# Three steps moved in the sparse-attention search, and four matmuls without a reader in nine slots of each group

## The chip, the cores and the metric

The kernel runs on one core of one Trainium2 chip. The metric is the device time of one execution in microseconds (us); the median of three runs is compared. Five engines work side by side, each through its own queue in order: TensorE (PE in the profile; its weight loads are PEld), VectorE (DVE), ScalarE (ACT), GpSimd (POOL) and SyncE (SP, which issues the DMAs here). They wait for one another through semaphores.

## The reference

Two transformer layers with modulation, on 8 sequences of 512 tokens, width 128. The first has windowed attention and a mixture of experts, the second a sparse attention, then a dense attention and a second mixture. The change touches the sparse attention alone:

```
scores = jnp.einsum('bhqd,bhkd->bhqk', Q, K) / np.sqrt(d)      # 16 heads, d = 8, s = 512
k_keep = int(s * (1.0 - SPARSITY))                             # 51 of 512
vals, idx = jax.lax.top_k(scores, k_keep)
sparse = jnp.zeros((n, s), scores.dtype).at[rows, idx.reshape(n, k_keep)].set(vals.reshape(n, k_keep)).reshape(b, H, s, s)
attn = jax.nn.softmax(sparse, axis=-1)                         # what is not kept counts as a score of 0
out = jnp.einsum('bhqk,bhkd->bhqd', attn, V)
```

For each row of 512 scores the kernel needs the value of the 51st largest, as a threshold.

## The kernel before

`search_attention` goes over 32 groups: 8 sequences by 4 quads of heads. A group is 16 tiles of 128 rows by 512 scores (4 heads by 4 blocks of tokens). A group is under way for several steps: while the scores of group g are made, the thresholds of an earlier group are closed and the softmax of a still earlier one runs. So each turn of the loop holds work of four groups. It is cut into 16 slots, and each engine has its own list of work by slot; the order on an engine is the order of that list.

In a turn, per slot:

- PE makes up to two tiles of scores (`cb`, L1253), a product `g_p` (L1272) that tells which scores lie under the threshold, and two products into `h_p` (L1281, L1282). In slots 0, 3, 8 and 12 it makes eight products with the values into `u_p` (L1238 in fp32, L1241 in bf16).
- DVE finishes a tile of an earlier group (`eight`, MAX8, L1397), copies a tile of new scores (`copy`, L1383) and turns `g_p` into `drop` (`masks`, L1465). `g_p` of the next slot waits for this `drop`.
- ACT counts in three passes of `Sign` (`tally`, L1333, L1337) how many scores of a row lie above a trial threshold, and makes the exponential of `h_p` (L1353). `h_p` has one buffer, so PE waits for this exponential.
- POOL updates the trial thresholds between the passes (`update`, `choose`) and multiplies scores by the sign (`under`, L1088).

Rows whose count is still too far off get one extra tile ("the extra tile"): at slot `MASK_AT` = 10 PE spreads a selection into `db` (L1292), DVE multiplies it by the queries (`extra`, L1451), POOL adds four parts (`join`), PE makes the scores in slot `SCORE_AT` = 12 (L1299), DVE copies them (L1456), ACT counts them in slot 14 (L1358), and POOL closes (`close`, L1169 to L1183). Its result `fail` feeds a small matmul at slot 0 of the next turn (L1259), which DVE reads as flags (L1491, L1492) and on which it branches.

After slot 12 DVE runs a chain of twelve small operations that turns counts and extremes into thresholds (L1514 to L1544). Only then comes the `drop` of slot 13, for which `g_p` of slot 14 waits. PE in slot 13 waits for the copied scores (`s_vcp`), then transposes results into `db`.

`db` has two banks of 512 columns. They carry, in turn, the flags, two transposed results, a transposed statistic, and in slots 10 to 12 the extra tile.

Of the kernel before, what the change touches and what calls it, by code (L numbers as in the profile page):

```python
# [11 lines left out]
P = 128  # L12
B = 8
S = 512
TB = S // P
# [258 lines left out]
def wait(eng, sem, value):  # L274


    if not (isinstance(value, int) and value <= 0):
        eng.wait_ge(sem, value)
# [565 lines left out]
def search_attention(nc, m, a):  # L844
# [13 lines left out]
    with ExitStack() as c:  # L858
# [80 lines left out]
        TOPS = 7 + 6 + 4  # L939
        N = B * QUADS  # L940
        LAG = 1
        HALF = 64 + ROWS
        OLD, NEW = 42, 11

# [31 lines left out]
        def released(eng, g, u):  # L976
            before, k = half(g, u)
            wait(eng, s_df[k], before + 1)
# [30 lines left out]
        with nc.Block() as blk:  # L1009
# [51 lines left out]
            def _(pool):  # L1061
# [4 lines left out]
                def emit(g, r, batch):  # L1066
# [118 lines left out]
                    def unders(js, back):  # L1185
                        if finals(g) if back == 2 else counts(g):
                            for j in js:
                                under(j, back)
# [21 lines left out]
                    unders((3, 4, 5), 1)  # L1210
                    if scores(g):
                        update(g, new, 0, 1)
                    unders((6, 7), 1)
                    if counts(g):
                        close()
                    have = (OLD if counts(g) else 0) + (NEW if scores(g) else 0) - (isinstance(g, int) and g == 0)
                    assert n[0] == have, (n[0], have)

# [6 lines left out]
            def _(pe):  # L1225
# [3 lines left out]
                def emit(g, r, batch):  # L1229
# [16 lines left out]
                    for s in range(SLOTS):  # L1246
# [54 lines left out]
                            mm.then_inc(s_vu, 1)  # L1301
                        if s == 13 and counts(g):
                            wait(pe, s_vcp, g)
                        if s == 13 and ends(g):
                            for k in range(2):
                                o = to(pe, g, f"F{k}")
                                wait(pe, s_u, 2 * (g - 3))
                                for t in range(TB):
                                    mm = pe.transpose(o[:, t * P:(t + 1) * P], u_sb[:, k, t * P:(t + 1) * P], m.ident[:, :])
                                mm.then_inc(s_du, 1)  # L1310
# [58 lines left out]
            def _(dve):  # L1369
# [76 lines left out]

                def extra(g, r, s):

                    if s == MASK_AT and counts(g):
                        wait(dve, s_mu, g)  # L1450
                        dve.tensor_tensor(q_sel[0:HALF, :, :, :].rearrange("p a t n -> p a (t n)"), db[0:HALF, :, :],  # L1451
                                          score_q[0:HALF, (r - 1) % 2, :, :], ALU.mult).then_inc(s_qm, 1)
                    if s == SCORE_AT and counts(g):
                        wait(dve, s_vu, g)
                        wait(dve, s_vk, g - 1)
                        dve.tensor_copy(score_v[:, :], db[:, 0, :]).then_inc(s_vcp, 1)  # L1456
# [10 lines left out]
                def emit(g, r, batch):  # L1467
                    q = r % 2
                    masks(g, 0)
                    if not finals(g):  # L1470
                        tile = 0
                        for s in range(1, 13):
                            for _ in range(FINALS[s] if scores(g) else 0):
                                copy(g, q, tile)
                                tile += 1
                            if s == SUMS_AT and ends(g):
                                sums(g)
                            masks(g, s)
                            extra(g, r, s)
                    if finals(g):  # L1480
                        n = [0]

                        def did(ins):
                            n[0] += 1
                            ins.then_inc(s_sel, 1)

                        def wait_own():
                            wait(dve, s_sel, 11 * (g - 2) + n[0])

                        o = used(dve, g, "flag")  # L1490
                        dve.tensor_copy(flags[:, 1:], o[0:1, 0:TILES]).then_inc(s_flag, 1)  # L1491
                        dve.tensor_reduce(flags[:, 0:1], o[0:1, 0:TILES], AX.X, ALU.max).then_inc(freed(g, "flag"), 1)  # L1492
                        released(dve, g, "flag")
                        wait_own()
                        for k in range(2):
                            wait(dve, s_cf[k], TILES // 2 * (g - 1))
                        at = (r - 2) % QUADS * TILES
                        did(dve.tensor_tensor(largest[:, :], rmax[:, q, :], m.mean[:, batch(2), at:at + TILES], ALU.add))
                        wait_own()
                        wait(dve, s_flag, g - 1)  # L1500
                        wait(dve, s_cfin, g - 1)
                        carry()
                        wait(dve, s_vk, g - 1)
                        carry()
                        dve.max(ext[:, q, TILES, 1:9], score_v[:, :]).then_inc(s_fin, 1)
                        any_flag = dve.value_load(flags[0:1, 0:1], min_val=0, max_val=2 * P)
                        with dve.If(any_flag > 0):
                            middle(g, r, batch, True)
                        with dve.Else():
                            middle(g, r, batch, False)  # L1510

                        wait(dve, s_fin, (TILES + 1) * (g - 1))
                        wait(dve, s_top, TOPS * TILES * (g - 1))
                        did(dve.tensor_tensor(pick[:, 0, :, :], ranks[:, :].unsqueeze(1).to_broadcast([P, TILES + 1, 9]),  # L1514
                                              count[:, q, :].unsqueeze(2).to_broadcast([P, TILES + 1, 9]), ALU.add))
                        wait_own()
                        did(dve.scalar_tensor_tensor(pick[:, 1, :, :], pick[:, 0, :, :], KEEP - 0.25, ext[:, q, :, :], ALU.is_gt, ALU.mult))
                        wait_own()
                        did(dve.scalar_tensor_tensor(pick[:, 2, :, :], pick[:, 0, :, :], KEEP + 1.25, pick[:, 1, :, :], ALU.is_lt, ALU.mult))
                        wait_own()  # L1520
                        did(dve.tensor_reduce(thr[:, :], pick[:, 2, :, :], AX.X, ALU.add))
                        wait_own()
                        did(dve.tensor_tensor(thr_plain[:, :], thr[:, 0:TILES], plain[:, q, :], ALU.mult))
                        wait_own()
                        did(dve.scalar_tensor_tensor(thr_all[:, :], solved[:, q, :], thr[:, TILES:], thr_plain[:, :], ALU.mult, ALU.add))
                        wait_own()
                        st, sr = stat[:, q, :, :, :], stat_rest[:, :, :, :]
                        wait(dve, s_fl, g - 3)
                        dve.tensor_scalar(stat[:, q, :, :, 0].rearrange("p t i -> p i t"), thr_all[:, :].rearrange("p (i t) -> p i t", t=TB),
                                          -0.5, None, ALU.mult).then_inc(s_sel, 1)  # L1530
                        dve.tensor_scalar(stat[:, q, :, :, 1].rearrange("p t i -> p i t"), largest[:, :].rearrange("p (i t) -> p i t", t=TB),
                                          0.0, -1.0, ALU.max, ALU.mult).then_inc(s_sel, 1)
                        n[0] += 2
                        wait_own()
                        if not isinstance(g, int) or g >= 3:
                            wait(dve, s_du, use(g - 1, "T") + 1)
                        pt = [stat_part[:, :, :, :, k] for k in range(3)]
                        did(dve.tensor_copy(pt[0], st))
                        wait_own()
                        did(dve.tensor_tensor(sr, st, pt[0], ALU.subtract))  # L1540
                        wait_own()
                        dve.tensor_copy(pt[1], sr).then_inc(s_split2, 1)
                        wait(dve, s_split2, g - 1)
                        dve.tensor_tensor(pt[2], sr, pt[1], ALU.subtract).then_inc(s_sp, 1)  # L1544
                    masks(g, 13)
                    if ends(g):
                        finish(g, r, batch)
                    masks(g, 14)
                    masks(g, 15)
                    if finals(g):  # L1550
                        o = used(dve, g, "T").bitcast(BF16)
                        wait(dve, s_st[q], 64 * alike(r, batch, 2))
                        dve.tensor_copy(statT[:, q, :], o[0:QUAD * STAT, 0:S]).then_inc(freed(g, "T"), 1)
# [740 lines left out]
```

## Time and profile before

| | us |
|---|---|
| median of three runs | 3815.55 |
| lowest and highest | 3810.49 and 3817.56 |
| the profiled execution | 3819.33 |
| its span, first to last instruction | 3817.1 |

The search takes the stretch from about 1100 to 2990 us of the span. The flags of successive groups are mostly about 56 us apart. In the views below a granted clock of 0.50 is TensorE's lower level (1.2 GHz) and 1.00 its upper one (2.4 GHz); figures between them are stretches with some of both. "Idle" in square brackets is the time for which an engine stood still ahead of an instruction, and the name after the arrow is what ended it.

### The profile page before, as it was taken

The numbers are of one execution on the slowest core, as the hardware profiler recorded it, in microseconds if no ns is written. First come the engines' busy times: TensorE is split into PE (matmuls) and PEld (weight loads), VectorE is DVE, ScalarE is ACT, GpSimd is POOL, SyncE is SP. The second block draws the span as 40 slices with busy tenths as digits, with TensorE's granted clock in tenths as the row PEclk, the third lists the DMA queues.
The fourth block names the chain that finished last, engine by engine and source line by source line (L and its number), as shares of the span: only waits on it lengthen the run. The fifth ranks groups of instructions, "written<-read, shape, count | busy, mean of one in ns | idle before, by whom it ended". The sixth has DMA issues, their size and how long they took to land. (4 is left out here: it accounts for less than half of the span.)

```text
span 3817.1 us, 66863 instructions
## 1 busy us (share of the span) xinstructions
PE 2846.4 (75%) x16288; PEld 1172.6 (31%) x16367; DVE 2335.1 (61%) x5178; ACT 2119.1 (56%) x4614; POOL 1159.9 (30%) x2620
## 2 busy tenths in 40 slices
PE   6888887997724766777767777777777746898877
PEld 4665665775401111111111111111111421222234
DVE  3544553334526677777777777777776426767745
ACT  2434333333357776777778777777773233656620
POOL 0000000001027555666656666565664010000000
PEclk8878888998755555555655555555555756979998
DMA  1000000000730000100100100100100062111100
GB/s 55 2 2 2 2 2 23 1 0 26 240 92 20 27 26 21 30 20 27 30 21 26 31 20 26 31 26 21 30 18 20 1 185 83 43 41 48 43 12 22
DMA packets 132834, 133.53 MB, mean 35 GB/s; under 512 B 16872, under 2 KB 115464, under 8 KB 132432
## 3 DMA queue, kind: packets, MB, share of 16 engines
q1 hardware_dynamic: 132432, 129.49, 11.6%
q14 instruction: 312, 2.56, 0.2%
q8 instruction: 90, 1.47, 0.2%
HBM read 73.73 MB, written 54.53 MB: 34 GB/s over the span
## 5 line engine op out<-in xcount | busy, mean ns | idle before, releaser
L1333 ACT ACTIVATE se_junk<-se_score,se_nt 128x512 bf16<-128x512 f32 x1024 | 725.5, 713 | 75.7 <-DVE se_score L1383 52.8
L1088 POOL TENSOR_TENSOR se_work<-se_side,se_score 128x512 f32<-128x512 bf16 x512 | 588.2, 1163 | 261.6 <-DVE se_ext L1397 218.6
L1353 ACT ACTIVATE se_w<-se_h_p 128x512 f32<-128x512 f32 x512 | 301.6, 589 | 463.6 <-PE se_h_p L1282 462.8
L1272 PE MATMUL se_g_p<-se_stack_q,se_stack_k 54*128 54x512 bf16 x512 | 295.3, 577 | 316.2 <-DVE se_drop L1465 312.0
L1465 DVE TENSOR_SCALAR se_drop<-se_g_p 128x512 bf16<-128x512 f32 x512 | 351.8, 687 | 163.1 <-PE se_g_p L1272 157.4
L1383 DVE TENSOR_SCALAR_CACHE_REDUCE se_score<-se_cb 128x512 f32<-128x512 f32 x512 | 346.3, 678 | 110.1 <-PE se_cb L1253 102.3
L1783 DVE TENSOR_REDUCE dn_stat<-dn_s_p 128x1 f32<-128x512 f32 x512 | 324.6, 684 | 140.2 <-PE dn_s_p L1725 136.7
L1397 DVE MAX8 se_ext<-se_work 128x8 f32<-128x512 f32 x512 | 350.9, 687 | 88.5 <-issue 88.5
L1337 ACT ACTIVATE se_side<-se_score,se_level 128x512 bf16<-128x512 f32 x512 | 362.5, 713 | 5.7 <-POOL se_level L1110 4.4
L1253 PE MATMUL se_cb<-se_score_k,se_score_q 48*128 48x512 bf16 x512 | 284.7, 591 | 85.4 <-DVE se_score L1383 52.7
L1763 ACT ACTIVATE dn_e<-dn_h_p 128x1024 f32<-128x1024 f32 x256 | 252.8, 1023 | 153.9 <-PE dn_h_p L1716 150.4
L1282 PE MATMUL se_h_p<-se_stack_q,se_stack_k 54*128 54x512 bf16 x512 | 291.3, 569 | 47.1 <-issue 27.0
L1281 PE MATMUL se_h_p<-se_drop,se_neg_i 128*128 128x512 bf16 x433 | 249.3, 576 | 46.7 <-ACT se_w L1353 46.3
L1725 PE MATMUL dn_s_p<-dn_stack_k,dn_stack_q 48*128 48x512 bf16 x512 | 199.0, 427 | 91.0 <-DVE dn_stat L1783 54.1
L1238 PE MATMUL se_u_p<-se_w,se_vq 128*32 128x512 f32 x1024 | 245.5, 1052 | 0.7 <-ACT se_w L1353 0.7
L1272 PEld LDWEIGHTS se_g_p<-se_stack_q,se_stack_k 54*128 54x128 bf16 x512 | 53.6, 105 | 544.7 <-DVE se_drop L1465 457.4
L1951 POOL COPY li_hs<-h2T 128x512 f32<-128x512 f32 (+1 forms) x8 | 4.9, 622 | 645.6 <-POOLq L2203 549.5
L1333 ACT ACTIVATION_READ_ACCUMULATOR se_junk<-se_score,se_nt 128x1 f32 x1024 | 196.9, 192 | 0.0
L1704 PE MATMUL dn_u_p<-dn_e,dn_vq 128*32 128x512 f32 x1024 | 149.9, 660 | 7.2 <-ACT dn_e L1763 7.1
L1281 PEld LDWEIGHTS se_h_p<-se_drop,se_neg_i 128*128 128x128 bf16 x512 | 53.1, 104 | 312.9 <-issue 159.6
L2045 ACT ACTIVATE ge_act<-ge_up_p 128x1024 f32<-128x1024 f32 x64 | 65.5, 1024 | 147.3 <-PE ge_up_p L2001 147.2
L2143 DVE SCALAR_TENSOR_TENSOR ge_acc<-ge_out_p,ge_share,ge_acc 128x128 f32<-128x128 f32 x224 | 64.7, 344 | 117.0 <-PE ge_out_p L2014 117.0
(346 smaller groups left out, 4906.1 us busy)
## 6 DMA issues: line engine op xcount, KB each, us to landing
parts<-ps_part SPq DMA_DIRECT2D x144, 128.0 KB, 2.3
se_stack_k<-parts SPq DMA_DIRECT2D x128, 96.0 KB, 2.6
parts<-pd_part SPq DMA_DIRECT2D x96, 128.0 KB, 2.4
v_store<-ps_v SPq DMA_DIRECT2D x8, 1024.0 KB, 4.5
se_vq<-v_store SPq DMA_DIRECT2D x32, 256.0 KB, 2.6
v_store<-pd_v SPq DMA_DIRECT2D x8, 1024.0 KB, 4.9
dn_vq<-v_store SPq DMA_DIRECT2D x32, 256.0 KB, 2.6
se_score_q<-parts SPq DMA_DIRECT2D x64, 96.0 KB, 2.3
```

Of the source, the lines that this page charges most:

```text
L1088: pool.tensor_tensor(work[:, j % 8, :], side[:, j, :], score[:, (r - back) % 2, j, :], ALU.mult).then_inc(s_wk, 1)
L1253: pe.matmul(cb[:, tile % 2, :], score_q[rows_of(i), r % 2, i // 2, t * P:(t + 1) * P], score_k[rows_of(i), r % 2, i // 2, :], start=True, ...
L1272: pe.matmul(g_p[:, :], stack_k[rows_of(i, STAT), q, SIDE_MASK, i // 2, at], stack_q[rows_of(i, STAT), q, i // 2, :], start=True, stop=True ...
L1281: pe.matmul(h_p[:, :], neg_i[:, :], drop[:, ch % 2, i, :], start=True, stop=False)
L1282: pe.matmul(h_p[:, :], stack_k[rows_of(i, STAT), q, SIDE_EXP, i // 2, at], stack_q[rows_of(i, STAT), q, i // 2, :], start=False, stop=True ...
L1333: act.activation(junk[:, n % 2, :], score[:, p, col, :], ACT.Sign, bias=nt[:, p, col:col + 1], accum_out=cs[:, p, rnd, col:col + 1]).then_ ...
L1337: act.activation(side[:, col, :], score[:, p, col, :], ACT.Sign, bias=level[:, p, col:col + 1], scale=-1.0, accum_out=cs[:, p, rnd, col:co ...
L1353: act.activation(w[:, ch % 2, i, :], h_p[:, :], ACT.Exp).then_inc(s_exp, 1)
L1383: dve.tensor_scalar(score[:, p, j, :], cb[:, j % 2, :], 1.0, LOW, ALU.mult, ALU.max, accum_out=rmax[:, p, j:j + 1]).then_inc(s_cf[j % 2], 1)
L1397: dve.max(ext[:, q, j, 1:9], work[:, j % 8, :]).then_inc(s_fin, 1)
L1465: dve.tensor_scalar(drop[:, ch % 2, i, :], g_p[:, :], 0.0, None, ALU.is_lt).then_inc(s_mk, 1)
L1783: dve.tensor_reduce(stat[:, r % 2, t, i:i + 1], s_p[:, n % 2, :], AX.X, ALU.max, negate=True).then_inc(s_max[n % 2], 1)
```

## The change

There are four edits in `search_attention`.

1. On POOL, `close` stands ahead of the products `under(6)` and `under(7)` of the new group and no longer behind them.
2. On DVE, the multiplication by the queries (L1451) moves from the end of slot 10 to the end of slot 11. PE's matmuls for it stay in slot 10.
3. On DVE, the copy of the extra scores (L1456) moves from the end of slot 12 into the threshold chain, behind the reduction `thr` (L1521). PE's matmuls for it stay in slot 12.
4. On PE, at the end of slots 1 to 9 of each group with `finals`, four matmuls of 128 rows by 512 columns are added: the bf16 identity as weights, the identity four times side by side as moving operand, into bank 1 of `db`. Nobody reads them. Ahead of the first PE waits until DVE has read the flags.

```
+        BUSY, BUSY_AT = 4, range(1, 10)
...
-                    unders((6, 7), 1)
                     if counts(g):
                         close()
+                    unders((6, 7), 1)
...
+                        if finals(g) and s in BUSY_AT:
+                            if s == BUSY_AT[0]:
+                                released(pe, g, "flag")
+                            for _ in range(BUSY):
+                                pe.matmul(db[:, 1, :], m.ident_b[:, :], m.ident_b[:, :].unsqueeze(1).to_broadcast([P, TB, P]),
+                                          start=True, stop=True)
...
-                    if s == MASK_AT and counts(g):
+                    if s == MASK_AT + 1 and counts(g):
                         wait(dve, s_mu, g)
...
-                    if s == SCORE_AT and counts(g):
+                def keep_extra(g):
+
+                    if counts(g):
                         wait(dve, s_vu, g)
                         wait(dve, s_vk, g - 1)
                         dve.tensor_copy(score_v[:, :], db[:, 0, :]).then_inc(s_vcp, 1)
...
                             extra(g, r, s)
+                        keep_extra(g)
...
                         did(dve.tensor_reduce(thr[:, :], pick[:, 2, :, :], AX.X, ALU.add))
+                        keep_extra(g)
                         wait_own()
```

## Rows read from the trace of the kernel before

**Rows 1.** The page's first line.
```profile
span 3817.1 us, 66863 instructions
```

**Rows 2.** Windows, slots 0, 1-3, 4-8, 9-12, 13-15: length, busy PE/PEld/DVE/ACT/POOL, clock, DMA share, GB/s.
```profile
1775.09:1779.60 4.51, 4.51 (x21) 0.94 (x21) 1.71 (x5) 4.30 (x13) 2.46 (x8) 0.50 0.03 7
1779.60:1789.89 10.29, 8.36 (x26) 1.54 (x25) 7.39 (x16) 5.71 (x17) 6.05 (x11) 0.50 0.24 64
1789.89:1804.93 15.04, 12.26 (x34) 2.29 (x34) 11.59 (x27) 15.04 (x41) 9.01 (x21) 0.50 0.06 23
1804.93:1818.18 13.25, 11.90 (x38) 2.69 (x38) 10.32 (x22) 11.09 (x30) 10.65 (x27) 0.50 0.00 1
1818.18:1831.04 12.86, 6.20 (x22) 2.11 (x22) 9.86 (x24) 7.10 (x19) 6.60 (x19) 0.63 0.10 31
```

**Rows 3.** Groups by line: count, busy us, mean ns, idle before, its releasers.
```profile
L1353 ACT ACTIVATE se_w<-se_h_p 128x512 f32<-128x512 f32 x512 | 301.6, 589 | 463.6 <-PE se_h_p L1282 462.8
L1451 DVE TENSOR_TENSOR se_q_sel<-se_db,se_score_q 112x1024 bf16<-112x1024 f32 x32 | 39.2, 1225 | 51.6 <-PE se_db L1292 51.4
L1456 DVE COPY se_score_v<-se_db 128x512 f32<-128x512 f32 x32 | 22.1, 692 | 65.4 <-PE se_db L1299 65.4
```

**Rows 4.** Timeline of DVE, slots 10 to 13 of that group: start, us, instruction.
```profile
1810.23 1.22 DVE L1451 TENSOR_TENSOR se_q_sel<-se_db,se_score_q 112x1024 bf16<-112x1024 f32 x1 [1.01 <-PE se_db L1292]
...
1818.29 0.69 DVE L1456 COPY se_score_v<-se_db 128x512 f32<-128x512 f32 x1 [2.03 <-PE se_db L1299]
1818.89 0.59 DVE L1514 TENSOR_TENSOR se_pick<-se_ranks,se_count 128x153 f32<-128x153 f32 x1
...
1821.58 1.17 DVE L1540 TENSOR_TENSOR se_stat_rest<-se_stat,se_stat_part 128x32 f32<-128x32 f32 x1
1822.78 1.08 DVE L1542 CAST se_stat_part<-se_stat_rest 128x32 bf16<-128x32 f32 x1
```

**Rows 5.** Timeline of DVE: the same chain's ends where POOL has nothing left.
```profile
2936.05 0.31 DVE L1514 TENSOR_TENSOR se_pick<-se_ranks,se_count 128x153 f32<-128x153 f32 x1
...
2938.92 0.21 DVE L1544 TENSOR_TENSOR se_stat_part<-se_stat_rest,se_stat_part 128x32 bf16<-128x32 f32 x1
```

**Rows 6.** Timelines of POOL, then DVE: products under (6), (7), and the first group's chain.
```profile
1821.54 2.27 POOL L1088 TENSOR_TENSOR se_work<-se_side,se_score 128x512 f32<-128x512 bf16 x2
...
1183.38 1.32 DVE L1517 SCALAR_TENSOR_TENSOR se_pick<-se_pick,se_ext 128x153 f32<-128x153 f32 x1
1184.73 1.16 DVE L1519 SCALAR_TENSOR_TENSOR se_pick<-se_pick 128x153 f32<-128x153 f32 x1
```

**Rows 7.** Timeline of POOL: the first instruction of close.
```profile
1772.21 0.19 POOL L1169 TENSOR_SCALAR se_err_v<-se_cs_v 128x1 f32<-128x1 f32 x1 [4.59 <-ACT se_side_v L1358]
```

**Rows 8.** Timelines of PE and ACT in slot 3: the value products, the exponential.
```profile
1785.70 1.93 PE L1238 MATMUL se_u_p<-se_w,se_vq 128*32 128x512 f32 x8
...
1789.71 0.60 ACT L1353 ACTIVATE se_w<-se_h_p 128x512 f32<-128x512 f32 x1 [1.97 <-PE se_h_p L1282]
```

**Rows 9.** Windows around changes of the granted clock (columns as in rows 2).
```profile
1886.80:1890.50 3.70, 3.70 (x19) 0.78 (x19) 1.71 (x5) 3.50 (x11) 2.45 (x8) 0.50 0.03 9
1890.50:1893.90 3.40, 1.47 (x11) 0.30 (x5) 0.59 (x1) 2.79 (x9) 0.00 (x0) 1.00 0.15 43
1893.90:1900.80 6.90, 5.54 (x19) 1.06 (x19) 5.68 (x15) 3.51 (x11) 4.93 (x11) 0.51 0.22 67
...
1760.80:1764.20 3.40, 2.63 (x17) 1.25 (x13) 2.61 (x5) 2.58 (x8) 2.99 (x6) 1.00 0.30 88
1764.20:1767.60 3.40, 0.00 (x0) 0.00 (x0) 3.02 (x7) 0.95 (x4) 2.92 (x5) 1.00 0.09 30
```

**Rows 10.** Timeline of PE: two 512-column matmuls at each level; transposes at the upper.
```profile
1817.21 1.03 PE L1299 MATMUL se_db<-se_score_k,se_q_sel 112*128 112x512 bf16 x2
...
1535.74 0.60 PE L1299 MATMUL se_db<-se_score_k,se_q_sel 112*128 112x512 bf16 x2
...
1762.34 1.09 PE L1309 MATMUL se_db<-ident,se_u_sb 128*128 128x128 f32 x8
```

## The prediction, made before the changed kernel ran

> **What bounds the kernel now.** The page's first line and the run's own time come first: the span is 3817.1 us [rows 1], the execution 3819.33, so 2.2 us lie around the span; the execution is 3.8 us (0.1%) above the median of 3815.55. Second, one group cut into five stretches [rows 2]. In 55.95 us PE is busy 43.2, DVE 40.9, ACT 43.2, POOL 34.8: no engine is full. In slots 4 to 8 ACT is (15.04 of 15.04). In slots 1 to 3 and 13 to 15 it is not (5.7 of 10.3, 7.1 of 12.9). Third, what ACT waits for, by line: 462.8 us, 14.5 per group, for PE's `h_p` [rows 3]. `h_p` needs `drop`, and a `drop` is one link in DVE's queue. So the turn is a loop through DVE's queue in slots 9 to 13, one exponential, `close`, the flags, DVE's branch, and then PE's queue in slots 1 to 3. Time taken out of any link is taken off every group, until ACT's 43.2 us a group fill the turn. Fourth, the granted clock: 0.50 in four of the five stretches [rows 2].
>
> **Moving the copy (edit 3).** DVE stands 2.03 us in slot 12 until PE has made the extra scores [rows 4]; over 32 groups 65.4 us, 2.04 each [rows 3]. Behind the waiting copy stand the threshold chain, the `drop` of slot 13 and PE's next product. Four chain operations (about 1.3 us) now run in that stall; with the copy's old place the chain also starts about 2.6 us earlier, so PE has some 3.9 us less than now from chain start to copy, against scores that end 0.1 us before the copy starts today. They end earlier too, since PE's slot 12 no longer follows a DVE held up in slot 10. I take the whole stall, -2.0 us; if PE is just as late as now, DVE saves only what it does meanwhile, -1.3. The copy's own 0.69 us stays on the chain. PE's transposes wait for it in slot 13, but the next `g_p` waits for the `drop` behind the chain anyway, which covers them; without that cover they would cost their length. ACT's count of the extra scores comes after the exponential of slot 14, later still. SP's loads for the next group wait for PE's product, not for the copy.
>
> **Moving the multiplication (edit 2).** DVE stands 1.01 us in slot 10 [rows 4], 1.6 on average with a few long ones [rows 3]. What is queued next there is a copy of scores whose matmul stands behind the same eight matmuls on PE. Most of the stall therefore turns into a wait for those scores: I take -0.1, between 0 and -1.6. POOL's `join` starts about 1.7 us later and PE's extra product still has the value products of slot 12 (1.93 us for their fp32 half in slot 3 [rows 8]) ahead of it.
>
> **Moving close (edit 1).** `close` does not wait for the two products: POOL stands idle 4.59 us until ACT's count is there [rows 7]. The gain is elsewhere. The chain takes 3.08 us from start to end where POOL has nothing to do (2936.05 to 2939.13) [rows 5], and 5.2 in the group shown, where L1514 takes 0.59 instead of 0.31, L1540 1.17 and L1542 1.08 [rows 4], just while POOL's products 6 and 7 run (1821.54, 2.27 us) [rows 6]. So DVE is blocked by them, some 1.8 us per group. The edit takes these off the chain. But the earlier chain now meets products 3 to 5. In the first group three products lie on it, and two of its operations took 1.32 and 1.16 [rows 6], some 1.9 us more than free. I take 0.4 us gained, between -1.8 and +0.5. The products now run behind `close`, where DVE's small operations around the flags may be held up: I take +0.3, at most one product, 1.15. The next threshold update on POOL comes 2.3 us later and has about that much in hand before ACT needs it.
>
> Shifts together: -2.0 - 0.1 - 0.4 + 0.3 = -2.2 us per group, between -4 and -0.5; over 32 groups **-70 us**.
>
> **The four matmuls (edit 4).** A pair of 512 columns takes 1.03 us at the lower level and 0.60 at the upper [rows 10]. Ends overlap, so for four I take 1.9 and 1.05, a little under two pairs. Nine slots are 36 matmuls a group: 17 us at the lower level, 9.5 at the upper. PE's idle time in slots 1 to 8 is 10.29 - 8.36 + 15.04 - 12.26 = 4.7 us [rows 2]. At the lower level 12 us would not fit. At the upper level PE's own 20.6 us shrink by the ratio 0.60 to 1.03 to 12, and 8.4 are added in eight slots: 20.4 of 25.3, which fits. So the clock decides.
>
> After slot 0, in which PE is busy 3.70 of 3.70 us with the value products in it, the clock rises to 1.00; PE then has 1.47 us of work in 3.40, waiting for DVE, and it falls back [rows 9]. That is the pattern in 18 of the 31 groups; in six more it rises in slot 3. The added matmuls stand just where it now falls. Another stretch at 1.00, with 2.63 us busy, was followed by a further one at 1.00 [rows 9]. With 1.05 us per slot added in slots of about 2.6 to 3 us, I expect the clock to be held from slot 1 to slot 9.
>
> What that gives: ACT waits 1.97 us for `h_p` in slot 3 [rows 8], behind four score matmuls and value products. At the upper level value products (about 2.3 us to 1.3), three other products and two scores save some 2.5 us, and the added ones take 1.05 back: -1.5. In slots 4 to 8 ACT is full, and nothing moves; DVE has its work too. In slots 8 and 9 the shorter value products against 1.05 leave -0.6, and faster matmuls in slot 10 -0.4. So -2.5 us in the 18 groups of 31. In the rest the added matmuls of slot 2 still run at the lower level, ahead of slot 3's value products: +1.9, less 0.9 won back in slots 8 to 10, +1.0. Mean (18 x -2.5 + 13 x 1.0) / 31 = -1.0, **-31 us**; bounds -2.5 per group (all held) and +11 (none: 17 added against some 6 idle in slots 1 to 9, 4.7 and the 1.35 of slots 9 to 12).
>
> A row against a rule: eight transposes, matmuls against the identity, took 1.09 us at the upper level [rows 10], inside the stretch of 2.63 us after which the clock was kept; without them it holds 1.54, near the 1.47 after which it fell [rows 9]. In the Trainium skill, "TensorE: Matmul & The Clock Gate", Part 4 (PE-mode transpose), the full clock is said not to engage for transpose mode, which does not count as busy in the same way. By that rule, if it held for these identity matmuls, the clock would not be held, and the sum would be that of the slower rival below; the rows speak against it.
>
> **Sum.** 3819.3 - 70 - 31 = 3718 on the profiled execution; less 3.8 for the median, **3715**.
>
> **Rivals.**
> - *Late rise* (0.17): the clock rises mostly in slots 3 or 4, the added matmuls give back what they win, and only part of the shifts is left: 3745 to 3795. For it: 13 of 31 groups do not rise early today.
> - *Held further* (0.13): all groups rise early, and products 3 to 5 hardly touch the chain: -2.5 and -3 per group, 3640 to 3685. For it: PE is denser from slot 0 on.
> - *Not held, slower* (0.13): matmuls of the identity don't hold the clock. Then it is +11 per group less 2.2: +282 us, about 4095; if half of the groups are so, (11 - 2.5) / 2 - 2.2 = +2.05, about 3880. It decides from about 35 groups in a hundred at the lower level: 0.35 x 11 - 0.65 x 2.5 is 2.2, the gain of the shifts. Against it: the transposes above.
> - *Nothing moves* (0.05): POOL's later products and the waits on scores take the place of both stalls, and the added work is hidden.
>
> **Chances.** Forecast 0.52, its own range 3680 to 3745. A measurement of this kernel can tell about 0.2% (7.6 us) from no change. Faster: 0.52 + 0.17 + 0.13 = 0.82; same 0.05; slower 0.13. The range 3640 to 3795 leaves out the slower rival and no change, 0.18.
>
> **What would show it.** Right: L1456 without a wait for PE, the chain short at L1540 and L1542, a granted clock near 1.00 in slots 1 to 9 and 0.50 in 13 to 15, the wait of L1353 down from 462.8 to about 370 us, flags some 53 us apart. Wrong: clock 0.50 in slots 4 to 8 with PE full and ACT waiting there; L1517 to L1538 at over 1 us, beside POOL's products 3 to 5; L1498 slowed behind the flags; DVE waiting for scores in slots 1 to 9.

## Result and profile after

| | before | after |
|---|---|---|
| median, side by side on one chip (us) | 3814.07 | 3795.95 |
| runs, lowest to highest | 10, 3809.15 to 3826.00 | 10, 3777.86 to 3807.86 |
| the profiled execution, and its span | 3819.33, 3817.1 | 3797.01, 3795.2 |

The ratio is 0.9944, 95% interval [0.9924, 0.9965]: 13 to 29 us faster, 18 by the medians, where 100 were forecast. Both halves of the forecast are in question, and the profile shows where to look. First the five stretches of one group again (before: [rows 2]; same slots, same columns).

```profile
1771.36:1775.66 4.30, 4.30 (x19) 0.80 (x17) 2.71 (x5) 4.30 (x12) 3.84 (x7) 0.50 0.02 6
1775.66:1789.20 13.54, 11.62 (x39) 2.54 (x37) 7.49 (x16) 6.78 (x18) 7.04 (x16) 0.71 0.20 56
1789.20:1802.75 13.55, 12.28 (x55) 3.54 (x54) 11.72 (x25) 12.71 (x36) 7.73 (x16) 1.00 0.06 20
1802.75:1814.44 11.69, 10.00 (x43) 2.64 (x42) 11.43 (x26) 10.96 (x30) 8.96 (x25) 0.85 0.00 1
1814.44:1825.68 11.24, 5.36 (x22) 2.08 (x22) 9.02 (x20) 8.14 (x23) 7.19 (x21) 0.80 0.12 36
```

The group takes 54.3 us where it took 55.9. Slots 4 to 8 run at 1.00 and are 1.5 us shorter, 9 to 12 and 13 to 15 are 1.6 us shorter each; but slots 1 to 3 are **3.3 us longer**, at a granted clock of 0.71. There the gain goes. The timeline of PE in slots 1 to 3 (start, us, instruction, idle before):

```profile
1776.77 0.39 PE L1283 MATMUL se_h_p<-se_stack_q,se_stack_k 54*128 54x512 bf16 x1
1777.09 1.04 PE L1309 MATMUL se_db<-ident_b 128*128 128x512 bf16 x4
1778.06 0.39 PE L1254 MATMUL se_cb<-se_score_k,se_score_q 48*128 48x512 bf16 x1
1780.37 0.60 PE L1273 MATMUL se_g_p<-se_stack_q,se_stack_k 54*128 54x512 bf16 x1 [1.92 <-DVE se_drop L1474]
1780.90 0.61 PE L1282 MATMUL se_h_p<-se_drop,se_neg_i 128*128 128x512 bf16 x1
1781.44 0.61 PE L1283 MATMUL se_h_p<-se_stack_q,se_stack_k 54*128 54x512 bf16 x1
1781.98 1.89 PE L1309 MATMUL se_db<-ident_b 128*128 128x512 bf16 x4
1783.80 1.03 PE L1254 MATMUL se_cb<-se_score_k,se_score_q 48*128 48x512 bf16 x2
1784.77 1.93 PE L1239 MATMUL se_u_p<-se_w,se_vq 128*32 128x512 f32 x8
```

The clock has risen by 1776.77 (0.39 us for a matmul that took 0.61). Then PE stands 1.92 us for DVE's `drop`, and behind that pause the matmuls are at the lower level again, up to the end of the value products: the added four take 1.89 instead of 1.04, the value products 1.93.

A slot is taken here to begin with its `g_p`, so the pause is the end of slot 1. Of the 29 groups from about 1250 us on, the clock had risen in slot 1 in 16. In 13 of them a pause of 1.83 us or more followed, and the granted clock of slot 2 was 0.68 or less; in the other three the pause was at most 1.34 us, and slot 2 ran at 1.00. In the remaining 13 groups the clock had not risen by then. Why the `drop` is late is in DVE's timeline, just ahead of it:

```profile
1772.61 0.15 DVE L1501 CAST se_flags<-se_db 1x16 int32<-1x16 f32 x1
1772.69 0.15 DVE L1502 TENSOR_REDUCE se_flags<-se_db 1x1 int32<-1x16 f32 x1
1773.23 1.17 DVE L1508 TENSOR_TENSOR se_largest<-se_rmax,mean 128x16 f32<-128x16 f32 x1 [0.39 <-DVE se_flags L1502]
1774.69 0.69 DVE L1515 MAX8 se_ext<-se_score_v 128x8 f32<-128x512 f32 x1 [0.28 <-DVE se_largest L1508]
1778.41 0.70 DVE L1404 MAX8 se_ext<-se_work 128x8 f32<-128x512 f32 x1 [3.03 <-issue]
```

and in POOL's:

```profile
1772.09 2.29 POOL L1089 TENSOR_TENSOR se_work<-se_side,se_score 128x512 f32<-128x512 bf16 x2
```

The addition `largest` on 16 columns takes 1.17 us, while POOL's products 6 and 7 run. They stand there since edit 1 put them behind `close`. This is no single case; the view of that source line (minimum, median and maximum ns of 32):

```profile
L1508 DVE TENSOR_TENSOR se_largest<-se_rmax,mean x32: 175/1168/1180, 1153.3 to 2898.3; 128x16 f32<-128x16 f32 x32
```

Before, the median was 176 ns:

```profile
L1498 DVE TENSOR_TENSOR se_largest<-se_rmax,mean x32: 174/176/424, 1149.0 to 2908.4; 128x16 f32<-128x16 f32 x32
```

Everything behind it on DVE, the branch, the first `eight` and the `drop` that PE waits for, is 1.0 us later.

The shifts themselves did what they say. The groups by line (busy us, mean ns, idle before; [rows 3] are the same lines before):

```profile
L1458 DVE TENSOR_TENSOR se_q_sel<-se_db,se_score_q 112x1024 bf16<-112x1024 f32 x32 | 38.9, 1215 | 0.0
L1465 DVE COPY se_score_v<-se_db 128x512 f32<-128x512 f32 x32 | 22.0, 689 | 8.7 <-PE se_db L1300 7.4
L1390 DVE TENSOR_SCALAR_CACHE_REDUCE se_score<-se_cb 128x512 f32<-128x512 f32 x512 | 347.7, 681 | 175.1 <-PE se_cb L1254 163.1 <-DVEq L1442 3.2 <-DVE se_count L1429 2.3
L1360 ACT ACTIVATE se_w<-se_h_p 128x512 f32<-128x512 f32 x512 | 300.7, 587 | 391.0 <-PE se_h_p L1283 390.6
```

The copy's stall fell from 65.4 us to 8.7, the multiplication's from 51.6 to 0.0; DVE's wait for new scores (L1390, before L1383) rose from 102.3 us to 163.1, and ACT's for `h_p` fell from 462.8 to 390.6. The line of the scores before:

```profile
L1383 DVE TENSOR_SCALAR_CACHE_REDUCE se_score<-se_cb 128x512 f32<-128x512 f32 x512 | 346.3, 678 | 110.1 <-PE se_cb L1253 102.3 <-DVEq L1435 3.1 <-DVE se_count L1422 2.0
```

### The profile page after: what moved, and what is told of

Same layout as the page of the kernel before. It is cut to its first block and busy times, and to the rows that moved or that the text cites. A ratio compares the mean times of both kernels' runs of the same rounds, so it can differ in the third digit from the quotient of the medians.

```text
span 3795.2 us, 69267 instructions
## 1 busy us (share of the span) xinstructions
PE 2957.2 (78%) x17519; PEld 1250.9 (33%) x17519; DVE 2369.5 (62%) x5178; ACT 2116.8 (56%) x4614; POOL 1164.1 (31%) x2620
## 3 DMA queue, kind: packets, MB, share of 16 engines
q8 instruction: 126, 2.06, 0.2%
## 5 line engine op out<-in xcount | busy, mean ns | idle before, releaser
L1340 ACT ACTIVATE se_junk<-se_score,se_nt 128x512 bf16<-128x512 f32 x1024 | 725.4, 712 | 134.4 <-POOL se_nt L1105 60.5
L1360 ACT ACTIVATE se_w<-se_h_p 128x512 f32<-128x512 f32 x512 | 300.7, 587 | 391.0 <-PE se_h_p L1283 390.6
L1390 DVE TENSOR_SCALAR_CACHE_REDUCE se_score<-se_cb 128x512 f32<-128x512 f32 x512 | 347.7, 681 | 175.1 <-PE se_cb L1254 163.1
L1273 PE MATMUL se_g_p<-se_stack_q,se_stack_k 54*128 54x512 bf16 x512 | 234.1, 457 | 248.6 <-DVE se_drop L1474 246.2
L1404 DVE MAX8 se_ext<-se_work 128x8 f32<-128x512 f32 x512 | 351.0, 687 | 95.3 <-issue 95.3
L1309 PE MATMUL se_db<-ident_b 128*128 128x512 bf16 x1152 | 352.2, 435 | 0.0
L1282 PE MATMUL se_h_p<-se_drop,se_neg_i 128*128 128x512 bf16 x512 | 238.2, 465 | 37.9 <-ACT se_w L1360 37.7
L1254 PE MATMUL se_cb<-se_score_k,se_score_q 48*128 48x512 bf16 x512 | 212.0, 454 | 59.5 <-DMA se_score_k<-parts 32.1
L1283 PE MATMUL se_h_p<-se_stack_q,se_stack_k 54*128 54x512 bf16 x512 | 237.4, 464 | 0.0
L1239 PE MATMUL se_u_p<-se_w,se_vq 128*32 128x512 f32 x1024 | 212.5, 917 | 0.7 <-ACT se_w L1360 0.7
L1309 PEld LDWEIGHTS se_db<-ident_b 128*128 128x128 bf16 x1152 | 97.1, 105 | 179.7 <-issue 126.2
```

The lines of the kernel that those rows point to most:

```text
L1273: pe.matmul(g_p[:, :], stack_k[rows_of(i, STAT), q, SIDE_MASK, i // 2, at], stack_q[rows_of(i, STAT), q, i // 2, :], start=True, stop=True ...
L1282: pe.matmul(h_p[:, :], neg_i[:, :], drop[:, ch % 2, i, :], start=True, stop=False)
L1309: pe.matmul(db[:, 1, :], m.ident_b[:, :], m.ident_b[:, :].unsqueeze(1).to_broadcast([P, TB, P]), start=True, stop=True)
L1340: act.activation(junk[:, n % 2, :], score[:, p, col, :], ACT.Sign, bias=nt[:, p, col:col + 1], accum_out=cs[:, p, rnd, col:col + 1]).then_ ...
L1360: act.activation(w[:, ch % 2, i, :], h_p[:, :], ACT.Exp).then_inc(s_exp, 1)
L1390: dve.tensor_scalar(score[:, p, j, :], cb[:, j % 2, :], 1.0, LOW, ALU.mult, ALU.max, accum_out=rmax[:, p, j:j + 1]).then_inc(s_cf[j % 2], 1)
```

## The experiments

Each time is the median beside the kernel before on the same chip, with the ratio and its 95% interval. "Held" counts groups of the trace whose slots 2 and 3 both ran at a granted clock over 0.95, of the same 29 groups, by windows. It was 1 before and 2 after. It is the count of one profiled execution, which need not lie near the median: 3748.30 us against 3760.05 with the close back, 3827.48 against 3803.17 with `largest` first. The expectations call theories by letters: A, the shifts gave little; B, they gave what was forecast and the matmuls took it back; D, added instructions cost at the loop's edges (the loop's body holds four groups); F, products 6 and 7 behind `close` delay `largest`, PE's pause in slot 1 gets longer, and the clock falls there; G, the move of `close` is a gain by itself.

### The halves of the change

Four kernels. Shifts without matmuls, in the changed kernel:

```
-        BUSY, BUSY_AT = 4, range(1, 10)
+        BUSY, BUSY_AT = 0, range(1, 10)
```

> The changed kernel with the number of added matmuls set to 0, so the three shifts alone. Theory A (the shifts give little, because GpSimd's products 3 to 5 now lie on the threshold chain and 6 and 7 on the flags): about 0.6 us per group, 3795 us, between 3780 and 3808. Theory B (the shifts give what was forecast and the matmuls take most of it back): 70 us, 3745, between 3730 and 3765. Under A the chain from drop 12 to drop 13 is 6 to 6.5 us long against 7.9 before, and the first operation behind the flags takes over 1 us in nearly all groups.

Matmuls without shifts: the kernel before with the lines at the end of PE's slots 1 to 9 (and their constants) added.

> The kernel before with the added matmuls alone, in slots 1 to 9. Theory A (what slots 4 to 11 win at the upper clock is lost in slots 1 to 3, where the matmuls run at the lower one): 3814 us, between 3795 and 3830. Theory B: 50 us slower, 3865, between 3845 and 3885. Under both the granted clock is 1.00 in slots 4 to 9 of most groups and mostly 0.50 in slots 1 to 3.

Matmuls from slot 4 on (`BUSY_AT = range(4, 10)`), 24 a group instead of 36:

> The changed kernel with the added matmuls in slots 4 to 9 alone. Theory A: slots 1 to 3 give back the 2.9 us per group that they lost, while the clock rises a little later: 3735 us, between 3710 and 3765. Theory C (without the matmuls of slots 1 to 3 the clock rises so late or so seldom that the others run at the lower level): 3800 or slower.

As many matmuls, but of 16 columns:

```
-   pe.matmul(db[:, 1, :], m.ident_b[:, :], m.ident_b[:, :].unsqueeze(1).to_broadcast([P, TB, P]), ...
+   pe.matmul(db[:, 1, 0:16], m.ident_b[:, :], m.ident_b[:, 0:16], ...
```

> The changed kernel with as many added matmuls and weight loads, but 16 columns each instead of 512 (16 columns of the identity). It leaves out most of TensorE's added time and keeps the count of instructions. Theory D (the longer list of instructions costs at each turn of the loop of four groups, seen as idle engines that wait for nothing the profile shows): about 15 us above the shifts alone. If the count costs nothing: the time of the shifts alone, within 6 us. In both the clock falls back to about 0.57 in the search.

| | us | ratio | held |
|---|---|---|---|
| shifts alone | 3784.91 | 0.9927 [0.9897, 0.9956] | 0 |
| matmuls alone | 3791.07 | 0.9951 [0.9929, 0.9973] | 11 |
| matmuls from slot 4 | 3780.31 | 0.9922 [0.9891, 0.9953] | 0 |
| thin matmuls | 3808.52 | 1.0002 [0.9975, 1.0029] | 0 |

The shifts alone are worth 17 to 39 us, not 70: A is nearer than B. The matmuls alone are a gain of 10 to 27 us and hold the clock in 11 groups; on top of the shifts they give nothing (0.9944 against 0.9927). So the two halves hinder each other. The time of the matmuls alone lies under the ranges of both theories, and neither had the clock held in slots 2 and 3. With the matmuls from slot 4 on, the ratio is that of the shifts alone, between what the two theories gave: the clock at 1.00 in slots 4 to 9 is worth no more than its matmuls cost.

The thin matmuls cost 0.75% (about 29 us, 13 to 44) against the shifts alone. In the view of PE's waits (us in total, times, longest), a wait that no other engine ends stands ahead of the flags' matmul. Thin matmuls:

```profile
PE se_db L1260 <- issue: 13.6, 5, 2.8
```

And in the page's table of DMA queues (packets, MB, share) more goes through the instruction queue q8, thin matmuls again:

```profile
q8 instruction: 144, 2.36, 0.3%
```

The shifts alone show no such wait and 88 packets, the 24 matmuls a group neither (90 packets). With 36 a group all kernels have both. The changed kernel's wait of PE:

```profile
PE se_db L1260 <- issue: 9.6, 3, 4.2
```

and its queue:

```profile
q8 instruction: 126, 2.06, 0.2%
```

So D holds from some size of the loop's body between 24 and 36 matmuls a group, but not for the whole price: 13.6 us of wait are half of the 29. The thin matmuls also occupy PE for 78.7 us in total (the wide ones in the changed kernel for 352.2), and what that costs was not followed up.

### Close, copy and PE's pause

The changed kernel with the close put back:

```
-                    if counts(g):
-                        close()
-                    unders((6, 7), 1)
+                    unders((6, 7), 1)
+                    if counts(g):
+                        close()
```

> The changed kernel with close put back behind products 6 and 7; copy, multiplication and added matmuls stay. Theory F (products 6 and 7 behind close block the operation that follows the flags by 1.0 us; DVE's branch and PE's pause in slot 1 come that much later, and the clock that the matmuls would hold falls back): the granted clock in slots 2 and 3 goes from about 0.6 to 0.8 or more, slots 2 and 3 get shorter by about 2.5 us together, 3765 us, between 3745 and 3785. Theory G (close's move is a gain, since two products leave the threshold chain): 3810, between 3800 and 3830, with the clock of slots 2 and 3 as in the changed kernel.

The kernel before with the close moved, and nothing else:

> The kernel before with close's move alone. Both effects are there without the matmuls: the chain loses products 6 and 7 (about 1.8 us) and the operation behind the flags gains 1.0. Theory F: 0.8 us per group left, 3788 us, between 3775 and 3805. If the two cancel: 3812, within 8.

The changed kernel with 12 matmuls in slot 1 (`BUSY if s > 1 else 12`):

> The changed kernel with 12 added matmuls in slot 1 and no longer 4, so that PE works through its pause. Theory F: where the clock has risen after slot 0 it is now held, and the groups split into short ones (about 52 us) and long ones (58 and more, where the 12 run at the lower level and delay slot 2); 3795 us, between 3770 and 3825. Theory H (the pause has nothing to do with the fall): no group under 53 us and 3830 or more.

The kernel before with the copy moved, and nothing else:

> The kernel before with the copy's move alone. The stall of 2.0 us in slot 12 goes, but products 3 to 5 of GpSimd and then 6 and 7 lie on the chain; from drop 12 to the chain's end about 6.5 us against 7.95. Theory A: 1.4 us per group, 3770 us, between 3755 and 3795. If the products take all of it back: 3812, within 8.

| | us | ratio | held | `largest`, median ns |
|---|---|---|---|---|
| close back | 3760.05 | 0.9868 [0.9838, 0.9898] | 13 | 176 |
| close moved alone | 3780.68 | 0.9920 [0.9896, 0.9944] | 0 | 1096 |
| slot 1 filled | 3780.97 | 0.9924 [0.9900, 0.9948] | 24 | 1168 |
| copy moved alone | 3777.14 | 0.9920 [0.9893, 0.9948] | 0 | 176 |

Undoing one of the four edits makes the kernel some 29 us faster (0.9868 against 0.9944) and brings the held groups from 2 to 13: F. Filling the pause holds the clock too (24 held), with `largest` as late as before: so the clock follows PE's idle time, not `largest` as such. But the time falls by only 8 us (between 20 less and 4 more): eight more matmuls have to be run, and the flags' matmul now stands 27.4 us in total in waits that no engine ends, where it stood 9.6. What the move of the close trades is seen in the kernel that has it alone (timeline of DVE, the threshold chain's end and then the flags):

```profile
1757.65 0.19 DVE L1540 TENSOR_TENSOR se_stat_rest<-se_stat,se_stat_part 128x32 f32<-128x32 f32 x1
1758.11 0.21 DVE L1544 TENSOR_TENSOR se_stat_part<-se_stat_rest,se_stat_part 128x32 bf16<-128x32 f32 x1
...
1767.33 1.18 DVE L1498 TENSOR_TENSOR se_largest<-se_rmax,mean 128x16 f32<-128x16 f32 x1 [0.39 <-DVE se_flags L1492]
```

L1540 took 1.17 us before [rows 4]. From the first operation of the chain to its last, the median over the trace falls from 5.63 us to 3.79, and `largest` takes 0.9 more: a gain of 0.9 per group, 29 us over 32 groups, and 30 were measured (0.8%). But with the copy moved as well, the chain runs earlier and meets products 3 to 5 instead, as the changed kernel's timeline of DVE shows:

```profile
1815.62 1.04 DVE L1540 TENSOR_SCALAR se_stat<-se_thr_all 128x16 f32<-128x16 f32 x1
...
1816.78 1.03 DVE L1549 CAST se_stat_part<-se_stat 128x32 bf16<-128x32 f32 x1
1817.84 1.08 DVE L1551 TENSOR_TENSOR se_stat_rest<-se_stat,se_stat_part 128x32 f32<-128x32 f32 x1
```

POOL beside it:

```profile
1815.41 3.47 POOL L1089 TENSOR_TENSOR se_work<-se_side,se_score 128x512 f32<-128x512 bf16 x3
```

Then the chain has nothing to win from the close, and the price at the flags is left. The copy alone and the close alone give 0.8% each; all three shifts together give 0.73%.

In the Trainium skill, "SBUF — State Buffer", section "Who interferes with whom", a DVE instruction with two SBUF inputs, or in a two-port mode, and a GpSimd instruction that reads SBUF block each other for a whole instruction. The trace agrees in size: 1.03 to 1.18 us beside products of 3.47 / 3 = 1.16.

### Four that leave F open

Copy and multiplication moved, close not, no matmuls (`BUSY = 0` in the kernel with the close back):

> The changed kernel with the close behind products 6 and 7 again and without the added matmuls: the copy's and the multiplication's move alone. It completes a square: close moved or not, matmuls or not. Theory F (behind close the two products delay DVE's operation on the maxima by 1.0 us, which lengthens PE's pause in slot 1, and the matmuls then stand at the lower clock): with the close back the matmuls should win, so this kernel should be slower than the one with the close back and the matmuls (3760), by about 0.6 to 1.0 us per group: 3780 to 3792, while with the close moved they cost 11 us (3785 to 3796). Rival J: the 1.0 us is lost the same way with and without the matmuls, and they give nothing in either place: then about 3785 - 31 = 3754, no slower than 3760. By both the operation takes about 0.18 us here in nearly all groups.

In the changed kernel `largest` is put ahead of the flags:

```
+  did(dve.tensor_tensor(largest[:, :], rmax[:, q, :], m.mean[:, batch(2), at:at + TILES], ALU.add))
   o = used(dve, g, "flag")
   dve.tensor_copy(flags[:, 1:], o[0:1, 0:TILES]).then_inc(s_flag, 1)
   ...
-  did(dve.tensor_tensor(largest[:, :], rmax[:, q, :], m.mean[:, batch(2), at:at + TILES], ALU.add))
```

> The changed kernel with one DVE operation (the addition that gives the largest values) put ahead of the flags, where DVE stands idle; close stays moved, the matmuls stay. Theory F: it takes about 0.2 us there in DVE's idle time, the branch comes 1.0 us earlier, PE's pause in slot 1 is as short as with the close back, and the time falls by some 31 us or more: 3750 to 3768. Rival K: products 6 and 7 hold up whatever DVE does next (the operations on the flags, the MAX8 of the extra scores, the first drop), so the delay only moves on: 3785 to 3797.

The same without matmuls:

> As the run before, without the added matmuls. Theory F with the delay gone: the matmuls are a gain again, so this is slower than the run before by 10 to 30 us: 3770 to 3790. Rival J: the matmuls are worth nothing or cost (they add instructions at the loop's edges, some 20 us by the thin ones): 3740 to 3760, faster than the run before.

The close back, matmuls in slots 1 to 3 only:

> The changed kernel with the close behind products 6 and 7 and the added matmuls in slots 1 to 3 only, 12 a group in place of 36. Theory D (each added instruction costs at the loop's edges, some 20 us for 1152): two thirds of that come back, about 13 us, and ACT is full in slots 4 to 8, where the clock then matters little: 3740 to 3752. Rival: the clock falls after slot 3, slots 8 to 10 run at the lower level and lose about 1.0 us per group: 3770 to 3795.

| | us | ratio | held |
|---|---|---|---|
| copy and multiplication | 3769.29 | 0.9892 [0.9859, 0.9925] | 0 |
| `largest` first | 3803.17 | 0.9959 [0.9937, 0.9981] | 2 |
| the same, no matmuls | 3780.32 | 0.9903 [0.9880, 0.9926] | 0 |
| close back, slots 1 to 3 | 3788.28 | 0.9951 [0.9921, 0.9981] | 9 |

With the close back the matmuls give 9 us (0.9868 against 0.9892, between -26 and +8), the right sign but not beyond doubt, and the kernel without them is faster than theory F had it (3780 to 3792). `largest` first missed outright: it was forecast at 3750 to 3768, and the matmuls cost 21 us there (9 to 34) where F had them gain 10 to 30. Its trace (DVE, the flags, the branch; a group at the loop's edge) shows why it is no clean trial:

```profile
1724.20 0.61 DVE L1504 TENSOR_TENSOR se_largest<-se_rmax,mean 128x16 f32<-128x16 f32 x1
1724.74 0.16 DVE L1506 CAST se_flags<-se_db 1x16 int32<-1x16 f32 x1
1724.82 0.15 DVE L1507 TENSOR_REDUCE se_flags<-se_db 1x1 int32<-1x16 f32 x1
1725.42 0.69 DVE L1515 MAX8 se_ext<-se_score_v 128x8 f32<-128x512 f32 x1 [0.45 <-DVE se_flags L1507]
1731.85 0.69 DVE L1404 MAX8 se_ext<-se_work 128x8 f32<-128x512 f32 x1 [5.74 <-issue]
```

The addition takes 0.61 us where it takes 0.18 with nothing beside it, since POOL's products run there too, and the wait behind the branch, 3.03 us in the changed kernel's group, is 5.74 here; over the search it rose from 95.3 us to 110.1. Half of the delay was taken away and about as much put back in that wait, and the clock fell as before. With matmuls in slots 1 to 3 only, theory D's saving did not come either: the clock falls again (0.63 in slots 4 to 8 of a group that was held up to there), and D's rival was right.

### The delay taken away cleanly

Products 6 and 7 go behind the first threshold update of the next turn, where POOL waits for DVE's first `eight` anyway (3.60 us idle with the close back):

```
-                    unders((8, 9), 2)
+                    unders((6, 7, 8, 9), 2)
...
                     if counts(g):
                         close()
-                    unders((6, 7), 1)
```

> The changed kernel with products 6 and 7 put behind the first threshold update of the next turn, where POOL stands idle for some 3.6 us ahead of product 8 while DVE stands in its branch. Close stays early, the matmuls stay. Theory F: neither the threshold chain's end nor DVE's operations around the flags lie beside them any more, so DVE's addition takes about 0.18 us, its MAX8 and branch start about 1 us earlier than in the changed kernel, PE's pause in slot 1 falls from 1.9 to about 1.0 us, and the clock is held from slot 1 on in at least as many groups as with the close back (12 of 29 groups at about 51 us): 3725 to 3755. Rival M (the clock's course and the fetch behind the branch are what matters, and they do not follow the pause): the addition is short, but the clock still falls in slot 2 in most groups: 3765 to 3800.

The same without matmuls:

> The run before without the added matmuls. Theory F: the shifts in their best case, at most 1.0 us a group better than with the copy's, the multiplication's and the close's move (3785): 3745 to 3770, and 10 to 30 us slower than with the matmuls, since no group holds the clock. Rival M: equal to the run before, or faster.

And with eight in slot 1:

> As the first of these three, with eight matmuls in place of four in slot 1, which fill PE's pause there where the clock is up. Theory F: the clock is held in nearly every group in which it has risen by slot 1; against it stand about 1 us where it rises in the pause and 2 us where it does not: 3715 to 3750. Rival M, or the added instructions at the loop's edges: 3750 to 3790, no faster than with four.

| | us | ratio | held |
|---|---|---|---|
| products later | 3743.15 | 0.9808 [0.9790, 0.9825] | 10 |
| the same, no matmuls | 3769.95 | 0.9872 [0.9851, 0.9894] | 0 |
| the same, eight in slot 1 | 3727.68 | 0.9763 [0.9742, 0.9784] | 19 |

In the first of them `largest` is short again (median 176 ns); in a held group:

```profile
1758.06 0.18 DVE L1507 TENSOR_TENSOR se_largest<-se_rmax,mean 128x16 f32<-128x16 f32 x1 [0.39 <-DVE se_flags L1501]
```

PE in slots 1 and 2 of that group:

```profile
1761.44 1.04 PE L1308 MATMUL se_db<-ident_b 128*128 128x512 bf16 x4
1762.41 0.39 PE L1253 MATMUL se_cb<-se_score_k,se_score_q 48*128 48x512 bf16 x1
1764.11 0.39 PE L1272 MATMUL se_g_p<-se_stack_q,se_stack_k 54*128 54x512 bf16 x1 [1.31 <-DVE se_drop L1473]
...
1765.06 1.04 PE L1308 MATMUL se_db<-ident_b 128*128 128x512 bf16 x4
1766.03 0.60 PE L1253 MATMUL se_cb<-se_score_k,se_score_q 48*128 48x512 bf16 x2
1766.57 1.06 PE L1238 MATMUL se_u_p<-se_w,se_vq 128*32 128x512 f32 x8
```

The pause is 1.31 us instead of 1.92, the matmuls behind it take 1.04 instead of 1.89, the value products 1.06 instead of 1.93. The same group's first three stretches:

```profile
1756.18:1760.49 4.31, 4.31 (x20) 0.80 (x17) 1.71 (x5) 4.12 (x13) 3.27 (x9) 0.50 0.03 8
1760.49:1769.94 9.45, 7.88 (x38) 2.27 (x37) 7.41 (x16) 6.63 (x18) 6.50 (x13) 1.00 0.31 87
1769.94:1783.49 13.55, 12.29 (x55) 3.54 (x54) 11.71 (x25) 12.71 (x36) 8.81 (x17) 1.00 0.04 15
```

Slots 1 to 3 take 9.45 us at 1.00, against 13.54 at 0.71 above; slots 4 to 8 are equal. Over the trace the clock had risen in slot 1 in 17 of 29 groups, about as often as in the changed kernel (16); of these 9 held it through slots 2 and 3, where 2 did. With the close back it was 13 of 21: more groups held, where theory F asked for at least as many with the products later. So the place of two POOL products decides what 36 matmuls on PE are worth:

| products 6 and 7 | shifts, no matmuls | with the matmuls | the matmuls give |
|---|---|---|---|
| behind `close` (as changed) | 0.9927 | 0.9944 | +6 us (-7 to +20) |
| ahead of `close` (old place) | 0.9892 | 0.9868 | -9 us (-26 to +8) |
| behind the next turn's update | 0.9872 | 0.9808 | -24 us (-35 to -14) |

(Differences of the ratios times 3815 us; the intervals add in squares.) The intervals of the first and the last do not overlap. With the slot-1 pause filled, 17 us more are won (7 to 28), and that kernel beats both: 3727.68 us, 2.4% under the kernel before.

## Why the prediction missed

**The copy's stall: right.** -2.0 forecast; its idle time fell by 56.7 us, 1.8 per group.

**The multiplication: right.** Its stall of 51.6 us went, and 53 came back as a wait for scores (L1390, from PE: 102.3 before, 155.7 with the shifts alone), the turn-over that was described.

**The close's two terms: the first right, the second mis-sized.** For the chain -0.4 was taken; with the shifts alone its median goes from 5.63 to 6.05 us with the copy's 0.60 now inside it, so -0.2. "The products now run behind `close`, where DVE's small operations around the flags may be held up: I take +0.3, at most one product, 1.15": here the value was chosen at a quarter of a bound that the trace then met in nearly every group (1168 ns against 176, +1.0). The shifts so sum to -1.8 + 0 - 0.2 + 1.0 = -1.0 per group, -32 us, where -2.2 and -70 were forecast; 28 us were measured, 17 to 39.

**The cost of the added matmuls: right.** 1.89 and 1.04 us for four were measured, 1.9 and 1.05 taken.

**The clock: the step that failed.** "I expect the clock to be held from slot 1 to slot 9" in 18 groups of 31, which was to give -31 us in all. The clock did rise in slot 1 about as often, in 16 groups of 29, but it was held through slots 2 and 3 in 2; the matmuls gave +6 us (-7 to +20). What was missing is the tie between two terms: the +0.3 for the flags was entered as length, while it also lengthens the very pause over which the clock had to be kept. A group whose clock rises in slot 1 and is lost again has no place in the sum, and 14 of 29 were such, 13 of them lost in that pause; their median is 54.5 us. By the ratios 79 us of the forecast are missing: 42 in the shifts, 37 in the matmuls. Of the 52 us between the changed kernel and the one with the products later, 21 (7 to 35) are also there without matmuls (0.9927 against 0.9872); the other 31 (13 to 48) are what the clock and its matmuls lose by the delay.

The lengths of the other two kinds of group came out, in part by luck. Held: 56.0 - 2.2 - 2.5 = 51.3 us was forecast, and the held groups' median is 51.4 with the close back and 50.8 with the products later; but the shifts of these two kernels give 1.3 and 1.5 us a group without matmuls, not 2.2, so by this reckoning holding gave more than 2.5. Risen late: 56.0 - 2.2 + 1.0 = 54.8 was forecast, and the 13 groups of the changed kernel whose clock had not risen in slot 1 have a median of 55.2; with -1.0 in place of -2.2 the price of a late rise is nearer 0.2 than 1.0.

**ACT full in slots 4 to 8: wrong, in the kernel's favour.** There "nothing moves", it said; in the groups shown they went from 15.04 to 13.55 us, with ACT busy 12.71. It did not count in the end, since the matmuls from slot 4 on alone changed nothing in the time.

**The rivals.** The late rise (0.17; 3745 to 3795) has the nearest time, one us short of the 3796 measured, but not the mechanism: the clock rose early about as often as forecast and was lost again. Two of the signs that were named for being wrong showed: operations of the chain at over 1 us beside products 3 to 5, and `largest` (L1498) slowed behind the flags. The identity matmuls do hold the clock: 1.00 over slots 4 to 8, where PE was busy 12.28 of 13.55 us. The rule of the Trainium skill, "TensorE: Matmul & The Clock Gate", Part 4 (PE-mode transpose), that the full clock does not engage for transpose mode, is not borne out by the trace when it is carried over to these matmuls, as [rows 10] had suggested. The threshold update behind `close`, said to have enough in hand, did have it. ACT has a new wait, 60.5 us in 31 groups against 9.1, but for a later update, the one behind `join`: it is 8.4 us with the close moved alone, 43.6 with the shifts alone and 54.5 with the matmuls alone, so the close is not its cause. It is as long in the fast kernel with the products later (60.1), so it does not tell the slow kernels from the fast one.

**Not priced at all: the loop's edges.** With 36 matmuls a group PE stood at some turns of the loop in a wait that no engine ends, 9.6 us in the changed kernel.

## What to carry to other kernels

Before work is added to keep TensorE's clock up, find the longest pause in the stretch where it has to be kept, and ask whether another edit of the same change lengthens it: a microsecond there cost about 52 us over 32 groups, some 21 of them as plain length. When POOL's two-input operations are moved, list DVE's small operations beside the old place and beside the new one, and look for a place beside a DVE idle time; here that made both edits worth their price. An edit whose parts are each worth 0.8% may be worth 0.7% in all, if they take the same blocked time from the same chain.

## What the runs showed that was not expected

- DVE waits some 3 us behind its branch in nearly every group (95.3 us over the search, nothing but "issue" in the trace). In the Trainium skill, "Runtime: NRT & Kernel Launch", section "Instruction fetch mechanics", a taken branch to a place that has not been fetched stalls for a DMA fetch, and instructions come in blocks of 16 KiB; the trace agrees with the blocks (2.06 MB in 126 packets are 16.3 KB each). One operation moved across the flags made that wait 14.8 us longer in total.
- The number of matmuls has a price of its own in a loop: 36 a group of 16 columns cost about 29 us (13 to 44), not all of it explained; 24 of 512 columns cost nothing that shows against the shifts alone.
- The same pause can keep or lose the clock: 1.31 us kept it in the group above (products later), 1.41 us lost it in a group of the kernel with `largest` first, where the clock had risen half a microsecond later after PE's matmul for the flags (5.0 us against 4.5). With the products later, pauses of 0.62 to 1.78 us kept it and pauses from 1.28 us on lost it. What else decides was not settled.
